# A graph layer before a mixture of experts: the self product moved to the end of the loop, six spans in place of eight, messages three products behind, and a bias matmul on 128 partitions

**Profiler page.** The page is one execution under the profiler, slowest core; times in us unless marked ns, Lnnn a source line. Parts: engine busy times, 40 slices in busy tenths (PEclk is TensorE's granted clock), DMA queues, the critical chain, the costliest instruction groups (busy, mean ns, idle before and its releaser), DMA issues. The chain is left out here.

```text
span 853.5 us, 11485 instructions
## 1 busy us (share of the span) xinstructions
PE 773.9 (91%) x3344; PEld 574.5 (67%) x3344; DVE 661.4 (77%) x1391; ACT 454.6 (53%) x641; POOL 272.1 (32%) x276
## 2 busy tenths in 40 slices
PE   2589989899999999999987758699999999999994
PEld 2366656576667767777743347588888888888883
DVE  6847986788888755655657779898999998999980
ACT  0221222444454454454545445487888877888861
POOL 2200003555656555666667600011111111111101
PEclk9999999999999999999996558799999999999998
DMA  9002336677766777888676608998898999999952
GB/s 278 3 11 88 115 105 193 218 236 246 228 211 206 244 251 237 280 251 255 205 247 199 195 30 261 393 390 303 310 347 285 364 367 385 384 380 377 367 188 25
DMA packets 79624, 206.12 MB, mean 242 GB/s; under 512 B 9559, under 2 KB 9559, under 8 KB 79582
## 3 DMA queue, kind: packets, MB, share of 16 engines
q1 hardware_dynamic: 59854, 144.41, 46.6%
q0 software_dynamic: 19728, 61.23, 25.1%
HBM read 177.80 MB, written 27.80 MB: 241 GB/s over the span
## 5 line engine op out<-in xcount | busy, mean ns | idle before, releaser
L555 POOL DMA_INDIRECT rows_sb<-h_dram,row_of x200 | 219.6, 1098 | 232.1 <-DVE row_of L605 102.4
L615 DVE TENSOR_TENSOR rows_lo<-rows_sb,rows_hi 128x512 fp32r<-128x512 f32 x200 | 136.7, 683 | 36.4 <-ACT rows_hi L677 36.2
L671 ACT COPY h_sb<-p_h 125x512 f32<-125x512 f32 x80 | 47.0, 587 | 206.8 <-PE p_h L728 206.8
L726 PE MATMUL p_h<-wt_hi_sb,xt_hi 128*125 128x512 f32 x320 | 135.0, 422 | 0.0
L727 PE MATMUL p_h<-wt_lo_sb,xt_hi 128*125 128x512 f32 x320 | 126.6, 396 | 0.0
L728 PE MATMUL p_h<-wt_hi_sb,xt_lo 128*125 128x512 f32 x320 | 126.5, 395 | 0.0
L677 ACT CAST rows_hi<-rows_sb 128x512 fp32r<-128x512 f32 x200 | 113.1, 620 | 21.7 <-DMA rows_sb<-h_dram,row_of 21.2
L572 DVE TENSOR_TENSOR wt_lo_sb<-w_nat,wt_hi_sb 128x512 fp32r<-128x512 f32 x64 | 44.0, 691 | 80.2 <-ACT wt_hi_sb L665 80.1
L745 PE MATMUL p_sum<-rows_hi,seg_hot 128*125 128x512 f32 x200 | 92.3, 461 | 14.1 <-DVE rows_lo L615 13.2
L592 DVE TENSOR_SCALAR told_hot<-block_iota,block_at,told 125x95 f16<-125x95 f16 (+1 forms) x340 | 89.8, 317 | 0.0
L746 PE MATMUL p_sum<-rows_lo,seg_hot 128*125 128x512 f32 x200 | 85.7, 429 | 0.0
(11 more groups left out here) (239 smaller groups left out, 1400.1 us busy)
## 6 DMA issues: line engine op xcount, KB each, us to landing
stage_up<-in_L_ffn_up_w SPq DMA_DIRECT2D x32, 1024.0 KB, 7.4
stage_gate<-in_L_ffn_gate_w SPq DMA_DIRECT2D x30, 1024.0 KB, 8.3
stage_down<-in_L_ffn_down_w SPq DMA_DIRECT2D x30, 1024.0 KB, 7.4
h_dram<-h_sb SPq DMA_DIRECT2D x80, 224.0 KB
w_nat<-in_L_gnn_W_rel SPq DMA_DIRECT2D x17, 1024.0 KB, 8.6
rows_sb<-h_dram,row_of POOLq DMA_INDIRECT x200, 4.5
h_dram<-h_sb SPq DMA_DIRECT2D x80, 26.0 KB
stage_gate<-in_L_ffn_down_w SPq DMA_DIRECT2D x2, 1024.0 KB, 8.6
```

The source lines that it names most:

```text
L555: nc.gpsimd.indirect_dma_start(rows_sb[:, b % ROWS], None, h_dram[0:1 + made(n) * TP], bass.IndirectOffsetOnAxis(ap=row_of[:, b:b + 1].bit ...
L615: v.tensor_tensor(rows_lo[:, b % PARTS], rows_sb[:, b % ROWS], rows_hi[:, b % PARTS].bitcast(F32), ALU.subtract).then_inc(part_lo, 1)
L671: s.copy(h_sb[:, i % OUTS], p_h[0:TP, i % 2]).then_inc(h_taken, 1)
L726: m.matmul(o, xt_hi[:, dc, at], wt_hi_sb[:, j % 2, dc], start=False, stop=False)
```

**Old kernel.**

| | us |
|---|---|
| three runs, median (range) | 855.25 (850.9 to 855.92) |
| the profiled execution, its own time | 855.62 |
| its span in the trace | 853.5 |
| PE busy in the span | 773.9 (91%) |
| DVE busy | 661.4 (77%) |
| ACT busy | 454.6 (53%) |
| POOL busy | 272.1 (32%) |

**Reference program.**

```python
xn = layernorm(x)                                        # [625, 512]
h_self = xn @ W_self.T + b_self
H_all = einsum('rod,nd->rno', W_rel, xn) + b_rel         # 16 relations: 8 for each direction
agg = segment_sum(H_all[rel, tails], heads) + segment_sum(H_all[rel + 8, heads], tails)   # 10625 edges, both ways
x = x + relu(h_self + agg)
y = layernorm(x); x = x + moe(y)                         # 16 experts, 512 -> 1024 -> 512, top 2
```

**Change tried.** The self product leaves the first block. `W_self` becomes a 17th set of weights (`j == 2 * R`), loaded and split in the loop like the others, and its 12 matmuls a tile go straight into `p_sum` after the messages of the spans before the last, ahead of that tile's last three messages. There is no bias matmul for it: `carry`, loaded by DMA with `b_self` in each row, is added by DVE in `normal`. The seeding by `sum_hi` and `sum_lo` and the last split of `p_sum` are gone; the first message of each tile starts its bank.

`SPANS` has six spans and 190 blocks in place of eight and 200. Counted from the inputs, the fullest bucket has 1129 edges of 1152 that its blocks hold, so one round is enough before and after. Messages follow a span three products after it is made (`LAG`), three a product, and a running sum caps them, so that what a cap held back isn't caught up. The rows' buffers are ten in place of eight. The bias matmul uses all 128 partitions. In the first block the scaling of nodes goes from DVE to ACT, and the ranks come from one reduction by maximum of PSUM, for which PE adds 2^14 times the one-hot. In the loop, a column of direction 0 has one `scalar_tensor_tensor` of 180 elements in place of two `tensor_scalar` of 95.

```diff
-SPANS = ((0, 0, 2, 5), (0, 2, 5, 7), (0, 5, 8, 7), (1, 0, 3, 7), (1, 3, 5, 5), (1, 5, 6, 3), (1, 6, 7, 3), (1, 7, 8, 3))
+SPANS = ((0, 0, 4, 9), (0, 4, 8, 9), (1, 0, 3, 7), (1, 3, 5, 5), (1, 5, 7, 5), (1, 7, 8, 3))
-LISTS = ((0, 5.5), (18, 3))
-PACE, START = 2.6, 19
-LOW, BIASES = 32, 2 * R + 1
-ROWS, PARTS, HOTS, OUTS = 8, 5, 8, 4
+LISTS = ((1, 5.5), (18, 2.5))
+LAG, START, PACE = 3, 17, 3.0
+LOW, BIASES = 32, 2 * R
+WEIGHTS = 2 * R + 1
+BIG = 2.0 ** 14
+ROWS, PARTS, HOTS, OUTS = 10, 5, 10, 4
...
+                at, taken = 0.0, []
+                for i in range(PRODUCTS + 1):
+                    if i > START:
+                        at = min(at + PACE, sum(T * s[3] for k, s in enumerate(SPANS) if made(k) <= i - LAG))
+                    taken.append(int(at))
                 def due(i):
-                    n = sum(T * s[3] for k, s in enumerate(SPANS) if made(k) <= i - 2)
-                    return max(0, min(n, int(PACE * (i - START))))
+                    return taken[max(i, 0)]
...
                     def ranks(k):
                         d, n, past = PARTS_OF[k]
-                        n_b = T * (past - n)
                         dve.wait_ge(ranks_full, k + 1)
-                        link("dve", dve, v.tensor_tensor(ranked[:, 0:n_b].rearrange("p (n b) c -> p n (b c)", b=T),
-                                                         bucket_hot[:, T * n:T * past].rearrange("p (n b) c -> p n (b c)", b=T),
-                                                         p_ranks[0:EP, 0:past - n, 0:T * EC], ALU.mult))
                         into = rank_part[:] if k == 2 else place_in[:, d]
-                        i = v.tensor_reduce(into, ranked[:, 0:n_b].rearrange("p b c -> p c b"), AX.X, ALU.add)
-                        i.then_inc(ranks_taken, 1)
+                        v.tensor_reduce(into, p_ranks[0:EP, 0:past - n, 0:T * EC].rearrange("p n (b c) -> p c n b", b=T),
+                                        AX.XY, ALU.max).then_inc(ranks_taken, 1)
...
+                    def scaled(t):
+                        act.wait_ge(scale_ready, t + 1)
+                        s.activation(xn[:, t], x_sb[:, t], ACT.Identity, bias=shift[:, t:t + 1], scale=rstd[:, t:t + 1]).then_inc(ln_ready, 1)
...
-                                for what in range(2):
-                                    i = v.tensor_scalar(told_hot[:, n % HOT_SETS, k, what * wide:(what + 1) * wide], block_iota[:, 0:wide],
-                                                        block_at[:, d, c:c + 1], told[:, d, what, c:c + 1], ALU.is_equal, ALU.mult)
+                                if d == 0:
+                                    i = v.scalar_tensor_tensor(told_hot[:, n % HOT_SETS, k, 0:2 * wide].rearrange("p (a b) -> p a b", a=2),
+                                                               block_iota[:, 0:wide].unsqueeze(1).to_broadcast([EP, 2, wide]), block_at[:, d, c:c + 1],
+                                                               told0[:, :, c:c + 1].to_broadcast([EP, 2, wide]), ALU.is_equal, ALU.mult)
...
                             def normal(t):
                                 dve.wait_ge(block_done, last_span + (t + 1) * last_in_tile)
-                                then(v.scalar_tensor_tensor(x2[:, t], p_sum[0:TP, t], 0.0, x_sb[:, t], ALU.max, ALU.add))
+                                then(v.tensor_tensor(carry[:, t], p_sum[0:TP, t], carry[:, t], ALU.add))
+                                then(v.scalar_tensor_tensor(x2[:, t], carry[:, t], 0.0, x_sb[:, t], ALU.max, ALU.add))
...
-                            for t in range(T):
-                                dve.wait_ge(sum_high, t + 1)
-                                v.tensor_tensor(sum_lo[:, t], p_sum[0:TP, t], sum_hi[:, t].bitcast(F32), ALU.subtract)
...
-                                m.matmul(o, select[:, j:j + 1].to_broadcast([LOW + BIASES, TP]), bias_parts[:], start=True, stop=False)
+                                m.matmul(o, select[:, j:j + 1].to_broadcast([P, TP]), bias_parts[:], start=True, stop=False)
...
-                            for t in range(T):
-                                m.matmul(p_sum[0:TP, t], ident_r[:], sum_hi[:, t], start=True, stop=False)
-                                m.matmul(p_sum[0:TP, t], ident_r[:], sum_lo[:, t], start=False, stop=False)
+                            def self_product(t):
+                                at, k = slice(t * TP, (t + 1) * TP), (2 * R) % 2
+                                for dc in range(KC):
+                                    if t == 0:
+                                        pe.wait_ge(w_low, KC * 2 * R + dc + 1)
+                                    m.matmul(p_sum[0:TP, t], xt_hi[:, dc, at], wt_hi_sb[:, k, dc], start=False, stop=False)
+                                    m.matmul(p_sum[0:TP, t], xt_hi[:, dc, at], wt_lo_sb[:, k, dc], start=False, stop=False)
+                                    m.matmul(p_sum[0:TP, t], xt_lo[:, dc, at], wt_hi_sb[:, k, dc], start=False, stop=False)
...
                             for t in range(T):
+                                self_product(t)
                                 for k in range(last_in_tile):
```

More of the change, by code:

```diff
@@ L265, in _ @@
                     pool.wait_ge(consts_ready, 5)
-                    q.tensor_tensor(select[:], ident[0:LOW + BIASES, 0:BIASES], ident[0:LOW + BIASES, LOW:LOW + BIASES], ALU.add)
-                    q.tensor_copy(ident_r[:], ident[0:TP, 0:TP]).then_inc(consts_ready, 1)
+                    q.tensor_tensor(select[:], ident[:, 0:BIASES], ident[:, LOW:LOW + BIASES], ALU.add)
+                    q.tensor_scalar(big16[:], ident[0:EP, 0:EP], BIG, None, ALU.mult).then_inc(consts_ready, 1)
+                    for n, (d, low, _, c) in enumerate(SPANS):
+                        if low == 0:
+                            q.memset(held[:, d], float(c * P))
+                            i = q.memset(first_block[:, d], 0.0)
+                    i.then_inc(edge_consts, 1)
+                    q.memset(first[:], 1.0)
                     q.memset(zero_rows[:], 0.0).then_inc(route_consts, 1)
@@ L374, in _ @@
-                    low_columns(T - 1)
-                    ranks(0)
+                    normal(1)
+                    dve.wait_ge(totals_full, 1)
+                    v.tensor_copy(totals[:], p_totals[0:EC, 0:BUCKETS]).then_inc(totals_ready, 1)
+                    scales(0)
+                    scales(1)
+                    for t in range(2, T):
+                        normal(t)
+                        scales(t)
+                        low_columns(t - 2)
                     dve.wait_ge(counts_full, 1)
-                    dve.wait_ge(edge_consts, 3)
+                    dve.wait_ge(edge_consts, 4)
@@ L383, in _ @@
                     v.tensor_scalar(n_rounds[:], crow[:, 0:1], 0.0, 1.0, ALU.max, ALU.add)
+                    ranks(0)
+                    low_columns(T - 2)
+                    low_columns(T - 1)
+                    blocks_and_told()
                     ranks(1)
-                    sum_rest(0)
-                    sum_rest(1)
+                    dve.wait_ge(bias_hi, 1)
+                    v.tensor_tensor(bias_parts[LOW:LOW + BIASES], bias_f[LOW:LOW + BIASES], bias_parts[LOW:LOW + BIASES].bitcast(F32),
+                                    ALU.subtract)
                     ranks(2)
-                    for t in range(2, T):
-                        sum_rest(t)
                     dve.wait_ge(ranks_taken, 3)
-                    v.tensor_tensor(place_in[:, 1], place_in[:, 1], rank_part[:], ALU.add)
+                    link("dve", dve, v.tensor_tensor(place_in[:, 1], place_in[:, 1], rank_part[:], ALU.max))
+                    v.tensor_scalar(place_in[:], place_in[:], BIG, None, ALU.subtract)
                 @block.scalar
@@ L633, in _ @@
                                 j, t = i // T, i % T
-                                if t and j + 1 < 2 * R:
+                                if t:
                                     w_rest(j + 1, t - 1)
@@ L650, in _ @@
                             normal(T - 1)
-                            for t in range(T):
-                                dve.wait_ge(sum_high, t + 1)
-                                v.tensor_tensor(sum_lo[:, t], p_sum[0:TP, t], sum_hi[:, t].bitcast(F32), ALU.subtract)
+                            v.memset(first[:], 0.0)
                             v.tensor_tensor(place_in[:], place_in[:], held[:], ALU.subtract)
@@ L664, in w_main @@
                                     act.wait_ge(w_loaded[j % 2], 16 * ((j + 1) // 2))
+                                if j == 2 * R:
+                                    s.activation(wt_hi_sb[:, j % 2, dc], w_nat[:, j % 2, dc], ACT.Copy, scale=first[:, 0:1]).then_inc(w_high, 1)
+                                    return
                                 s.copy(wt_hi_sb[:, j % 2, dc], w_nat[:, j % 2, dc]).then_inc(w_high, 1)
@@ L708, in _ @@
                             x2_copy(T - 1)
```

(3 more changed lines are left out.)

163 lines of the change are left out of this document (70 added, 93 removed).

**Predicted.** The prediction took PE to bound the loop, and gathers, then DVE, the tail. First block -25.5, loop -27, tail -10.8 and end -2.5 sum to -65.8 from 855.6, giving 789.8; it predicted 789.5 us, range 776 to 806.

**After the run.** Change in run time: -6.7%.

The changed kernel takes 798.58 us (median of ten runs, 793.88 to 804.2); the kernel before, run on the same chip, 857.21 (median of ten, 850.9 to 860.39). The ratio is 0.933, 95% interval 0.929 to 0.937. Predicted were 789.5 us and a range of 776 to 806. The profiled execution took 797.59 us and has a span of 795.7, 57.8 less than before.

The account below looks back on a forecast made before the run.

Parts of the forecast that it names:

- the cut in four: Time before the experts' block, split at product 1, the loop's last paced message, the last normalised tile and the next block.
- what covers the last splits: End: five splits of p_sum gone, 3 us; turning, copying and logits of the last tile would cover 0.5 of it.
- my two bounds: First block: a reduction read from PSUM, 2.2 ns an element by the rows, could be 1.1 or wait for banks; 2.8 us either way.
- The hole: Loop: 0.38 us lost a product around the bias matmul on 49 partitions, gone on 128; 30.0 us over 79 products.
- the rival by which a load on 128 partitions would stand in front of its matmul: Loop: bias weights load of 0.18 us exposed in each product, 14 us stay, 804 us; chance 0.05.
- all on the path: Loop: all 30.0 us saved at the bias matmuls shorten the kernel, as PE is the bound.
- the term of waits: Loop: 13.4 us of waits before, net 3 us more after the change.
- a rival (0.14, 13 us): Loop: DMA or DVE bounds products with messages, 52 products 0.25 us longer, 13 us, 802.5 us; chance 0.14.
- to add nothing for the loads of weights: Loop: the 17th weights, 1 MB more to load, cost nothing under cover of PE; uncovered splits would be 2.4 us.
- The waits of the first 17 products: Early loop: PE's waits for columns of direction 0, about 5 us, go to 1 with a column at 0.43 us.
- the first rival: Tail: PE at the low clock takes 9.5 us a tile, above DVE's 6.0, 12 us more, 801.5 us; chance 0.15.
- the 2 us set aside for it: Tail: 2 us added to the forecast for stretches of PE at the low clock.

Follow-up runs that it names:

- the earlier weights: The changed kernel with the weights load for relation j+2 issued behind the store of product 5j+2 in place of 5j+4: 787.74 us, ratio 0.920.
- the old rule: The changed kernel, six spans kept, with messages due as before (2.6 a product from product 19, two products behind, with catch-up): 817.40 us, ratio 0.957.

**Why the prediction was right, and where it was off.**

The time, the cut in four and the main mechanism of each stretch held. The waits of the loop, the start of the tail, the reductions of the first block and what covers the last splits were mis-sized, and one rival was partly true.

- **Start, -25.5 predicted, -27.1 measured.** DVE ends at 34.3 rather than 37. A reduction read from PSUM takes 1.2 ns an element (1.49 us for 1275), near the lower of my two bounds; I had used the rows' 2.2. Product 1 follows DVE's end 7.4 us later, as product 0 waits for its weights and begins at the low clock (its matmuls start 0.43 us apart).
- **The bias matmul.** The hole went in full, 0.38 us a product, and the rival by which a load on 128 partitions would stand in front of its matmul was false: the load on 128 partitions of the earlier trace rows and those shown above on 128 and 80 run beside matmuls. The section that I named for it, of the Trainium skill (TensorE: Matmul & The Clock Gate, Part 3, The mechanism), has a second case that I left out, a load into the background weight buffer. Its rule of other row groups fails here, where a load on 128 partitions starts at 363.67 beside a matmul on 128 at 363.66; the second case would fit, but no row shows which buffer a load goes to. The step "all on the path" failed: 15 to 22 us of 30 arrived.
- **The loop, -27 predicted, -20.5 measured: the term of waits.** I took 16.4 us of waits (13.4 + 3); 349.1 - (356.2 - 30) = 22.9 were there. With the earlier weights 338.7 - 326.2 = 12.5 are left, so about 10.4 of them are late weights; some of these were already among the 13.4, as the kernel before has such waits too. I had seen the DMA load rise and priced it as a rival (0.14, 13 us), as something spread over 52 products. It came as five or six long products instead, for each of which one load is late. The step that missed was to add nothing for the loads of weights: two products shrank from 9.6 to 8.8 us, while the loads that ACT waited for took 8.6 to 10.8 us from issue to cast before and 8.7 to 11.5 after.
- **The loop, smaller terms.** The waits of the first 17 products didn't go to 1 us: 62.5 - 17 x (3.03 + 0.42) = 3.9 are there, after 5.1 before, as a column of direction 0 takes DVE 0.48 us for 0.43 assumed. In products 23 to 37 DVE was busy for 87% of the time, where I had named over 90%.
- **The tail, -10.8 predicted, -8.4 measured.** DVE's 6.0 us a tile was right, and the first rival, PE at the low clock, was false: over the tail it was 0.96, and the 2 us set aside for it weren't needed. The start was late: I let the gathers be at message 166 at the loop's end, with 15 to go at 1.41 us; they were at 164, and the gather of the message in question is issued at 416.14, 25.3 us after the loop's end in place of 21.2. Then landing and cast took 5.2 us as predicted. (By the formula of due the messages left before were 44, not 42; no term hangs on it.)
- **The end, -2.5 predicted, -1.3 measured.** The splits went, but what is late next, turning, copy and logits of the last tiles, covered 1.7 of the 3 us (DVE waits 3.51 us for the logits), where I counted 0.5.
- **Nothing costs extra in the experts' block**: -0.5 us.

The loop, the tail and the end gained 10.1 us less than predicted, the first block and the experts' block 2.1 more; the sum was 65.8 and the trace gave 57.8. That the time came so near is in part this balance.

**What to carry to other kernels.**

Price a removed stall on the bounding engine by what the others can follow: here a half to three quarters of it arrived, and issuing one kind of load earlier was worth 10.8 us more. When a loop gets faster, compute for each DMA the time from issue to need again, and look first at the waits that it already has. And a rule that spreads work must be matched to the sizes it spreads: with six spans the old rule cost 19 us; with eight spans under the new rule it was 21 to 28, the work of two more spans included.

**What the runs showed that I had not expected.**

A float32r matmul on 48 or 49 partitions amid ones on 128 costs 0.38 to 0.40 us more than its 0.23, on 80 nothing. Late in a burst messages come 1.3 to 1.45 us apart, behind POOL's gathers at 1.25 and more, where DVE could do one in 0.80. Sixty more matmuls in a stretch where PE idles raised the granted clock there (0.96 with them, 0.64 without) and cost no time.
